# Plain normalised rows in the scatter, and ScalarE's transposed copy ahead of its exponentials

## The chip, the cores and the metric

The kernel runs on one core of one Trainium2 chip. The metric is the device time of one execution in microseconds (us), smaller is better. The engines are named as the profile names them: PE is TensorE (PEld its weight loads), DVE is VectorE, ACT is ScalarE, POOL is GpSimd, SP is the engine that issues most transfers. "L637" is line 637 of the kernel before.

## What is computed

There are 64 sequences of 64 tokens with 128 features, in f32. The steps are:

- A cross-attention with 8 heads. Each sequence's keys are 64 rows of a context (with a rotary embedding) and its own 64 rows; the result is added to x.
- A self-attention with 16 heads of width 8 behind a layer norm; its result is added to x as well.
- A second layer norm, `hn2 = z * g2 + b2`, where z is the plain normalised row. A gate picks one of 8 experts for each token by the largest of 8 logits of hn2. The expert is a two-layer network, 128 to 512 to 128, with a relu.
- The output is the residual plus the chosen expert's row.

## The kernel before

All five engines run hand-written instruction streams that meet at semaphores. Nothing reorders an engine's queue: an instruction that waits holds all behind it.

**First attention.** A software pipeline of slots s = 0 to 63, one sequence each; four slots make a group g. In an even slot PE issues `scores` for sequences s and s+1 (L1183), `p_transposes(s-1)` (L1192), `project_x` for the next group (L1152) and `values(s-1)` (L1202). In an odd slot it issues `project_q`, `p_transposes(s-1)`, `outputs` (L1211), `project_kl`, `values(s-1)`, and in every second pair the key transposes of a later group (L1145). Between them the other engines work for sequence s: DVE takes the row maximum (`row_max`, L825), ACT four exponentials (`exps`, L637), DVE the reciprocal of their sums (`recip`, L853), POOL the product (`normalise`, L511), PE the transposes. The transposed tile `prT` is copied out of the PE's accumulator bank by ACT for odd sequences (`pT_copy_act`, L656) and by DVE for even ones (`pT_copy`, L831). `values` waits for this copy. DVE also computes the rotary embedding (L841, L845), which stands ahead of its `pT_copy` in the queue. In the first pair of slots of a group (s a multiple of 4; called pair A below) POOL has the layer norm's `ln_scale` (L487, L490) ahead of `normalise(s)`. The second pair (pair B) does not have it. The groups from 14 on have no `ln_scale` either, and the last group (s = 60 to 63) has no projections.

**Second attention and gate.** A pipeline of slots s = -6 to 36, one tile of 128 tokens each, two slots to a group. DVE normalises tile t = s-3 into a buffer `hz` (`b_apply`, L964) when POOL's `b_scale` (L562, L564) has the factor. PE transposes `hz` (L1321), ACT copies it with g2 and b2 as per-partition scale and offset into `gT` (L739), PE computes the logits. POOL's `b_affine(t)` multiplies `hz` by g2 (L570) and adds b2 (L573), both into the row `payh(t)`, then adds the first residual to the row's second half `payx(t)` (L576). POOL also expands the keys (`key_blocks`, L552; the scores of the next group wait for it) and, as soon as the positions of a chunk of tiles are known, writes the tiles row by row into expert order with indirect transfers (`scatter`, L598). The scatters have fixed slots: two in each odd slot from s = 15 to 29, three in s = 30 and 31, two in 32, four in 34 and 35, and the last four behind the pipeline.

**Experts.** When all scatters have landed and DVE has worked out each block's expert, 39 blocks of 128 sorted rows are loaded, transposed by PE (L1406), copied by DVE (`hT_copy`, L1082), multiplied with w1, passed through bias and relu (two quarters by ACT, L772, two by DVE, L1088), multiplied with w2, and finished by DVE (L1095, L1100, L1101). Ahead of the first block PE runs 20 matmul records that only keep its clock up (`keep_warm`, L1334).

Of the kernel before, what the change touches and what calls it, by code (L numbers as in the profile page):

```python
# [19 lines left out]
ALU = mybir.AluOpType  # L20
# [3 lines left out]
P = 128  # L24
# [76 lines left out]
def build(nc, kv_rows, x_tiles, consts, rows, cols, proj_w, xo_w, ffn_w, moe_w1, moe_w2, out):  # L101
    with ExitStack() as ctx:
# [76 lines left out]
        hz = [sb(f"hz{i}", [P, D]) for i in range(2)]  # L179
# [148 lines left out]
        b_g = sem("b_g")  # L328
        hn2_ready = sem("hn2_ready")
# [125 lines left out]
        def _(pool):  # L455
# [102 lines left out]
            def b_scale(t, par):  # L558
                pool.wait_ge(b_mv, t + 1)
                wait(pool, b_z, t - 1)  # L560
                apart(pool)
                pool.tensor_scalar(vet[:], mvt[par][:, 1:2], 1.0, EPS, ALU.mult, ALU.add).then_inc(b_ve, 1)  # L562
                pool.wait_ge(b_ve, t + 1)
                pool.tensor_tensor(sct[par][:], vet[:], negh[:, 0:1], ALU.pow).then_inc(b_sc, 1)  # L564

            def b_affine(t, q):
                pool.wait_ge(b_z, t + 1)
                hv = payh(t)
                apart(pool)
                pool.tensor_tensor(hv, hz[q][:], rowb[:, R_G2 * D:(R_G2 + 1) * D], ALU.mult).then_inc(b_g, 1)  # L570
                pool.wait_ge(b_g, t + 1)
                apart(pool)
                pool.tensor_tensor(hv, hv, rowb[:, R_B2 * D:(R_B2 + 1) * D], ALU.add).then_inc(hn2_ready, 1)  # L573

# [3 lines left out]
            def slot2(s, g):  # L578
                even = s % 2 == 0
                if valid(s - 3, TILES):  # L580
                    b_affine(s - 3, (s - 3) % 2)
                if valid(s - 2, TILES):
                    b_scale(s - 2, s % 2)
                if even and valid(g + 1, GROUPS):
                    key_blocks(g + 1, (g + 1) % 2)
# [7 lines left out]
            def scatter(c, t):  # L593

                pool.wait_ge(pos_ready, c + 1)
                pool.wait_ge(hn2_ready, t + 1)
# [27 lines left out]
        def _(act):  # L624
# [48 lines left out]
            def slot(i, j):  # L673
                s, g, jj = UN * i + j, 2 * i + j // GB, j % GB
                if valid(s, B):
                    exps(s, j % 2)
                if j % 2 == 0 and valid(s - 1, B):
                    pT_copy_act(s - 1, 1)
# [107 lines left out]
        def _(dve):  # L786
# [173 lines left out]
            def b_apply(t, par):  # L960
                dve.wait_ge(b_sc, t + 1)
                wait(dve, gT_psum, t - 1)
                wait(dve, b_g, t - 1)
                dve.tensor_scalar(hz[par][:], payx(t, 1)[:, 0, :], mvt[par][:, 0:1], sct[par][:, 0:1],  # L964
# [114 lines left out]
            def hT_copy(n, q):  # L1079
                dve.wait_ge(m_hT_psum, n + 1)  # L1080
                wait(dve, m_1_psum, n - 1)
                dve.tensor_copy(hT[q], bk[0][:, 0:P]).then_inc(m_hT, 1)  # L1082
# [43 lines left out]
        def _(pe):  # L1126
# [192 lines left out]
            def g_transpose(t, q):  # L1319
                pe.wait_ge(b_z, t + 1)  # L1320
                pe.transpose(bk[6][:, 3 * P:4 * P], hz[q][:], ident).then_inc(gT_psum, 1)  # L1321
# [167 lines left out]
```

## Time and profile before

| what | value |
| --- | --- |
| median of 3 runs | 719.4 us (718.61 to 721.8) |
| the profiled execution's own time | 718.58 us |
| its span, first to last instruction | 716.8 us |
| PE busy | 595.7 us, 83% of the span |
| DVE busy | 469.9 us, 66% |
| POOL busy | 371.1 us, 52% |
| ACT busy | 367.2 us, 51% |
| mean granted TensorE clock | 0.969 of full speed |

The profile shows one execution. A row of a timeline has the start in us, the duration in us, the engine, the line, the operation with its output and input, and in brackets how long the engine stood idle before it and what released it. The end of a matmul is modelled, so a busy PE is not PE at its peak. Of the span, 32 to 362 us are the first attention, 380 to 570 us the second, 570 to 599 us the routing and the last scatters, and the rest the experts.

### The profile page before, as it was taken

To read this page: it belongs to the slowest core of one execution; us is meant where nothing else is said; L and a number is where in the kernel's file an instruction comes from. 1 tells how busy PE (TensorE), PEld (TensorE's weight loads), DVE (VectorE), ACT (ScalarE), POOL (GpSimd) and SP (SyncE) were. 2 spreads that over 40 slices of the span, in tenths; PEclk is the share of its full clock that TensorE was granted. 3 is DMA by queue.
4 is the path that set the end of the run, shared out by engine and by line. 5 is a ranking of instruction groups with operands and counts; after the bars stand their busy time and mean duration, and the time that the engine had idled before them with its cause. 6 is when DMAs were issued, how large, how long until landed. Compare 5 with 4: busy or idle time off the path is not lost.

```text
span 716.8 us, 18456 instructions
## 1 busy us (share of the span) xinstructions
PE 595.7 (83%) x5667; PEld 466.8 (65%) x5668; DVE 469.9 (66%) x1287; ACT 367.2 (51%) x1082; POOL 371.1 (52%) x490
## 2 busy tenths in 40 slices
PE   2778888888888888898789999999999749888883
PEld 1566667667766766777655766766676536777772
DVE  1678768767787776776226888688796644554542
ACT  1255555655555556556515776576665403444441
POOL 4255554454545444453133766588785871333332
PEclk9999999999999999999899999999999959999997
DMA  5304434555534359960000000000000112222220
GB/s 173 148 16 179 155 112 116 154 154 154 153 106 113 97 148 264 283 166 1 2 1 2 1 4 2 1 17 32 17 32 17 53 66 78 71 77 59 70 60 9
DMA packets 46328, 60.26 MB, mean 84 GB/s; under 512 B 2612, under 2 KB 41783, under 8 KB 45760
## 3 DMA queue, kind: packets, MB, share of 16 engines
q1 hardware_dynamic: 43488, 53.23, 25.7%
q0 software_dynamic: 2784, 6.32, 2.5%
q8 instruction: 31, 0.51, 0.3%
q14 instruction: 25, 0.20, 0.1%
HBM read 18.23 MB, written 41.77 MB: 84 GB/s over the span
## 4 chain that ended last, share of the span: by engine, by line
PE 49%; DVE 18%; issue 11%; POOL 7%; DVEq 6%; ACT 5%; DMA 1%; SPq 0%; POOLq 0%; ACTq 0%
PE bank L1211 8%; PE bank L1202 7%; PE bank L1152 6%; PE bank L1183 5%; PE bank L1334 5%; DVEq L385 5%; ACT pr L637 3%; PE bank L1280 3%; PE bank L1290 3%; PE bank L1304 2%; PE bank L1192 2%; DVE nmax L825 2%; POOL pr L511 2%; DVE nmax L921 2%; DVE kk_all L1088 2%
## 5 line engine op out<-in xcount | busy, mean ns | idle before, releaser
L637 ACT ACTIVATE pr<-bank,nmax 128x128 f32<-128x128 f32 x256 | 90.5, 369 | 39.4 <-DVE nmax L825 39.4
L1202 PE MATMUL bank<-prT,kvu 128*128 128x256 f32 x256 | 70.9, 400 | 47.5 <-ACT prT L656 46.9
L1152 PE MATMUL bank<-kvT,pw 128*128 128x256 f32 x384 | 102.0, 391 | 2.3 <-ACT qbd_all L645 1.4
L1202 PEld LDWEIGHTS bank<-prT,kvu 128*128 128x128 f32 x256 | 46.6, 193 | 65.3 <-ACT prT L656 59.3
L845 DVE TENSOR_TENSOR rs<-bank,cst 32x512 f32<-32x512 f32 x128 | 87.9, 687 | 1.7
L511 POOL TENSOR_TENSOR pr<-pr,rsum 128x512 f32<-128x512 f32 x64 | 66.6, 1040 | 31.3 <-DVE rsum L853 31.3
L505 POOL TENSOR_TENSOR kk_all<-rc,rs 128x512 f32<-128x512 f32 x32 | 40.6, 1269 | 77.5 <-DVE rs L845 77.5
L825 DVE TENSOR_REDUCE nmax<-bank 128x4 f32<-128x512 f32 x64 | 43.7, 683 | 56.3 <-PE bank L1183 56.2
L616 POOL DMA_INDIRECT out<-qbd_all,ids x39 | 38.3, 983 | 78.0 <-DVE qbd_all L1101 75.1
L1152 PEld LDWEIGHTS bank<-kvT,pw 128*128 128x128 f32 x384 | 70.2, 196 | 11.7 <-ACT qbd_all L645 2.4
L665 ACT ACTIVATE uT<-bank 128x512 f32<-128x512 f32 x64 | 38.3, 598 | 54.9 <-PE bank L1202 54.9
L1211 PE MATMUL bank<-wvo,uT 128*128 128x128 f32 x512 | 63.3, 277 | 0.7 <-ACT uT L665 0.7
L1211 PEld LDWEIGHTS bank<-wvo,uT 128*128 128x128 f32 x512 | 60.3, 193 | 1.6 <-ACT uT L665 1.6
L637 ACT ACTIVATION_READ_ACCUMULATOR pr<-bank,nmax 128x1 f32 x256 | 53.2, 208 | 0.0
L1280 PE MATMUL bank<-kbd,pw 32*64 32x256 f32 x512 | 42.3, 398 | 10.0 <-DVE qbd_all L924 7.7
L772 ACT ACTIVATE kk_all<-bank,colv 128x128 f32<-128x128 f32 x78 | 24.5, 364 | 45.8 <-PE bank L1420 45.8
L650 ACT ACTIVATE kk_all<-bank 128x512 f32<-128x512 f32 x32 | 19.1, 597 | 52.7 <-PE bank L1152 52.7
L1192 PE MATMUL bank<-cst,pr 128*128 128x128 f32 x256 | 41.9, 287 | 4.9 <-POOL pr L511 4.9
L1429 PE MATMUL bank<-w2s,kk_all 128*128 x312 | 44.4, 285 | 1.4 <-DVE qbd_all L1095 1.4
L1082 DVE COPY qbd_all<-bank 128x128 f32<-128x128 f32 x39 | 11.4, 292 | 52.0 <-issue 27.4
L720 ACT ACTIVATE qbd_all<-qbd_all 128x512 f32<-128x512 f32 x64 | 36.7, 621 | 16.3 <-DVE qbd_all L924 15.7
L1420 PE MATMUL bank<-qbd_all,kk_all 128*128 128x128 f32 x312 | 43.9, 284 | 0.2
(150 smaller groups left out, 1342.2 us busy)
## 6 DMA issues: line engine op xcount, KB each, us to landing
sorted_rows<-fillb SPq DMA_DIRECT2D x14, 2441.5 KB, 11.8
kvraw<-kv_rows SPq DMA_DIRECT2D x16, 256.0 KB, 2.8
qbd_all<-sorted_rows SPq DMA_DIRECT2D x27, 128.5 KB, 2.1
x<-x_tiles SPq DMA_DIRECT2D x1, 2048.0 KB, 7.5
w1s<-moe_w SPq DMA_DIRECT2D x1, 2048.0 KB, 7.3
w2s<-moe_w SPq DMA_DIRECT2D x1, 2048.0 KB, 11.8
kk_all<-sorted_rows SPq DMA_DIRECT2D x12, 128.5 KB, 2.1
rowb<-rows SPq DMA_DIRECT2D x1, 1024.0 KB, 7.6
```

The source lines that it names most:

```text
L505: pool.tensor_tensor(kk_x[par][:, 2 * v:2 * v + 2], rc.rearrange("p (a b k) -> p a b k", a=2, b=GB), rs.rearrange("p (a b k) -> p a b k", ...
L511: pool.tensor_tensor(pv, pv, rsum[q][:, 0:PAIRS].rearrange("p (a k) -> p a k", k=1) .to_broadcast([P, PAIRS, P]), ALU.mult).then_inc(p_nor ...
L637: last = act.activation(pr[q][:, p * P:(p + 1) * P], bS[q][:, p * P:(p + 1) * P], ACT.Exp, bias=nmax[q][:, p:p + 1], accum_out=esum[q][:, ...
L825: dve.tensor_reduce(nmax[q][:, 0:PAIRS], bS[q][:].rearrange("p (a k) -> p a k", a=PAIRS), AX.X, ALU.max, negate=True).then_inc(max_done, 1)
L845: last = dve.tensor_tensor(blocks(rs)[to], blocks(bK)[frm], cst[frm, C_SIN:C_SIN + S].rearrange("p (b k) -> p b k", b=1).to_broadcast([32, ...
L1152: last = pe.matmul(out[:, a * GB * S:(a + 1) * GB * S], w[:, p * P:(p + 1) * P], kv.rearrange("p (b k) -> p b k", b=GB)[:, :, first:first ...
L1192: last = pe.transpose(bPT[:, p * P:(p + 1) * P], pr[q][:, p * P:(p + 1) * P], ident)
L1202: last = pe.matmul(uv[:, :, c, :], group(kvu[par], 2 * u + c), pv[:, :, c, :], start=True, stop=True)
L1211: last = pe.matmul(bO[:, 0:D], uT[q][:, k * P:(k + 1) * P], wvo[:, k * D:(k + 1) * D], start=(k == 0), stop=(k == XH - 1))
L1280: last = pe.matmul(bS[r % 2][64 * b:64 * b + 64, part * QUADS * S:(part + 1) * QUADS * S], qT[par][rp, n * S:(n + 1) * S], kbd[par][rp, n ...
L1420: last = pe.matmul(bk[1 + 2 * q + c // 2][:, (c % 2) * P:(c % 2 + 1) * P], w1c[q][:, c * P:(c + 1) * P], hT[q], start=True, stop=True)
L1429: last = pe.matmul(bk[5 + q][:, 0:D], mT[q][:, c * P:(c + 1) * P], w2s[:, bass.ds(e * (FC * D) + c * D, D)], start=(c == 0), stop=(c == FC ...
```

## The change

The change has two parts.

1. `b_apply` writes the plain normalised row straight into `payh(t)`; the buffer `hz` and POOL's two products and sums with g2 and b2 are gone. PE's transpose for the gate reads `payh(t)`. POOL's remaining addition, now `add_x`, is issued behind `b_scale` instead of ahead of it. g2 and b2 are applied in the experts, in DVE's `hT_copy`, which becomes a `tensor_scalar` with two per-partition columns (features lie on the partitions there). Waits that guarded `hz` are removed.
2. In even slots of the first attention ACT issues `pT_copy_act(s-1)` ahead of `exps(s)` instead of behind it.

```diff
@@ POOL, second attention @@
             def b_scale(t, par):
                 pool.wait_ge(b_mv, t + 1)
                 wait(pool, b_z, t - 1)
-                apart(pool)
                 pool.tensor_scalar(vet[:], mvt[par][:, 1:2], 1.0, EPS, ALU.mult, ALU.add).then_inc(b_ve, 1)
...
-            def b_affine(t, q):
+            def add_x(t):
+
                 pool.wait_ge(b_z, t + 1)
-                hv = payh(t)
-                apart(pool)
-                pool.tensor_tensor(hv, hz[q][:], rowb[:, R_G2 * D:(R_G2 + 1) * D], ALU.mult).then_inc(b_g, 1)
-                pool.wait_ge(b_g, t + 1)
-                apart(pool)
-                pool.tensor_tensor(hv, hv, rowb[:, R_B2 * D:(R_B2 + 1) * D], ALU.add).then_inc(hn2_ready, 1)
-
                 rv = payx(t, 1)[:, 0, :]
                 pool.tensor_tensor(rv, rv, x1[:, bass.ts(t, D)], ALU.add).then_inc(res_ready, 1)
 
             def slot2(s, g):
                 even = s % 2 == 0
-                if valid(s - 3, TILES):
-                    b_affine(s - 3, (s - 3) % 2)
                 if valid(s - 2, TILES):
                     b_scale(s - 2, s % 2)
+                if valid(s - 3, TILES):
+                    add_x(s - 3)
...
             def scatter(c, t):
 
                 pool.wait_ge(pos_ready, c + 1)
-                pool.wait_ge(hn2_ready, t + 1)
                 pool.wait_ge(res_ready, t + 1)
@@ ACT, first attention @@
+                if j % 2 == 0 and valid(s - 1, B):
+                    pT_copy_act(s - 1, 1)
                 if valid(s, B):
                     exps(s, j % 2)
-                if j % 2 == 0 and valid(s - 1, B):
-                    pT_copy_act(s - 1, 1)
@@ DVE @@
             def b_apply(t, par):
                 dve.wait_ge(b_sc, t + 1)
-                wait(dve, gT_psum, t - 1)
-                wait(dve, b_g, t - 1)
-                dve.tensor_scalar(hz[par][:], payx(t, 1)[:, 0, :], mvt[par][:, 0:1], sct[par][:, 0:1],
+                dve.tensor_scalar(payh(t), payx(t, 1)[:, 0, :], mvt[par][:, 0:1], sct[par][:, 0:1],
                                   ALU.subtract, ALU.mult).then_inc(b_z, 1)
...
             def hT_copy(n, q):
                 dve.wait_ge(m_hT_psum, n + 1)
                 wait(dve, m_1_psum, n - 1)
-                dve.tensor_copy(hT[q], bk[0][:, 0:P]).then_inc(m_hT, 1)
+                dve.tensor_scalar(hT[q], bk[0][:, 0:P], colv[:, K_G2:K_G2 + 1], colv[:, K_B2:K_B2 + 1], ALU.mult,
+                                  ALU.add).then_inc(m_hT, 1)
@@ PE @@
-                pe.transpose(bk[6][:, 3 * P:4 * P], hz[q][:], ident).then_inc(gT_psum, 1)
+                pe.transpose(bk[6][:, 3 * P:4 * P], payh(t), ident).then_inc(gT_psum, 1)
```

## Rows read from the trace of the kernel before

**Rows 1.** Waits of 50 to 340 us: who waited for whom, total, times, longest
```profile
PE bank L1202 <- ACT prT L656: 40.3, 28, 1.6
```

**Rows 2.** Timeline of a pair B, PE: start, duration, instruction, idle before
```profile
228.96 0.66 PE L1192 MATMUL bank<-cst,pr 128*128 128x128 f32 x4
...
231.87 1.13 PE L1202 MATMUL bank<-prT,kvu 128*128 128x256 f32 x4 [1.39 <-ACT prT L656]
...
236.79 1.03 PE L1202 MATMUL bank<-prT,kvu 128*128 128x256 f32 x4
```

**Rows 3.** Timeline of the same pair, ACT
```profile
229.82 0.37 ACT L637 ACTIVATE pr<-bank,nmax 128x128 f32<-128x128 f32 x1 [1.11 <-DVE nmax L825]
...
231.21 0.61 ACT L656 ACTIVATE prT<-bank 128x512 f32<-128x512 f32 x1
233.04 0.60 ACT L665 ACTIVATE uT<-bank 128x512 f32<-128x512 f32 x1 [1.22 <-PE bank L1202]
233.53 0.36 ACT L637 ACTIVATE pr<-bank,nmax 128x128 f32<-128x128 f32 x1
```

**Rows 4.** Timeline of the same pair, DVE
```profile
235.56 0.69 DVE L831 COPY prT<-bank 128x512 f32<-128x512 f32 x1
```

**Rows 5.** Timeline of a pair A, PE
```profile
244.54 0.66 PE L1192 MATMUL bank<-cst,pr 128*128 128x128 f32 x4 [0.18 <-POOL pr L511]
```

**Rows 6.** Timeline of the pair of s = 60, PE
```profile
344.43 2.08 PE L1202 MATMUL bank<-prT,kvu 128*128 128x256 f32 x4 [2.25 <-ACT prT L656]
346.30 1.06 PE L1192 MATMUL bank<-cst,pr 128*128 128x128 f32 x4
```

**Rows 7.** Timeline of the same pair, POOL
```profile
344.18 1.04 POOL L511 TENSOR_TENSOR pr<-pr,rsum 128x512 f32<-128x512 f32 x1 [3.56 <-DVE rsum L853]
```

**Rows 8.** Stretches: from:to, length, PE busy, granted clock, DMA share, GB/s
```profile
345.00:346.00 1.00, 1.00 (x4) 0.50 0.00 0
```

**Rows 9.** Timeline, PE's attention transposes of slots 7, 11, 13, 19, 21, 27
```profile
421.14 1.04 PE L1290 MATMUL bank<-cst,qbd_all 128*128 128x128 f32 x8
...
443.06 1.04 PE L1290 MATMUL bank<-cst,qbd_all 128*128 128x128 f32 x8
...
458.94 1.04 PE L1290 MATMUL bank<-cst,qbd_all 128*128 128x128 f32 x8
...
493.27 1.04 PE L1290 MATMUL bank<-cst,qbd_all 128*128 128x128 f32 x8
...
507.36 1.04 PE L1290 MATMUL bank<-cst,qbd_all 128*128 128x128 f32 x8
...
541.90 1.75 PE L1290 MATMUL bank<-cst,qbd_all 128*128 128x128 f32 x8
```

**Rows 10.** Timeline of slot 26 to 27, PE's next scores
```profile
540.29 0.66 PE L1280 MATMUL bank<-kbd,pw 32*64 32x256 f32 x8 [0.78 <-issue]
```

**Rows 11.** Stretch of the second attention: PE, PEld, DVE, ACT, POOL busy
```profile
380.00:560.00 180.00, 168.90 (x2265) 122.19 (x2268) 147.78 (x393) 114.60 (x251) 127.68 (x221) 0.98 0.04 13
```

**Rows 12.** Timeline of slot 31, POOL
```profile
566.74 0.47 POOL L570 TENSOR_TENSOR pay<-hz,rowb 128x128 f32<-128x128 f32 x1
...
567.78 0.48 POOL L576 TENSOR_TENSOR pay<-pay,x 128x128 f32<-128x128 f32 x1
568.35 0.19 POOL L562 TENSOR_SCALAR vet<-mvt 128x1 f32<-128x1 f32 x1
```

**Rows 13.** Timeline of slot 34, DVE
```profile
580.33 0.35 DVE L964 TENSOR_SCALAR hz<-pay,mvt,sct 128x128 f32<-128x128 f32 x1 [2.40 <-POOL sct L564]
```

**Rows 14.** Timeline ahead of the experts, PE
```profile
587.39 11.74 PE L1334 MATMUL bank<-w1s,cst 128*128 128x512 f32 x20
```

**Rows 15.** Timeline of one expert block, DVE
```profile
640.78 0.29 DVE L1082 COPY qbd_all<-bank 128x128 f32<-128x128 f32 x1 [1.15 <-PE bank L1420]
641.01 0.61 DVE L1088 TENSOR_SCALAR kk_all<-bank,colv 128x128 f32<-128x128 f32 x2
641.54 0.28 DVE L1095 TENSOR_TENSOR qbd_all<-bank,rowb 128x128 f32<-128x128 f32 x1
```

More of the change, by code:

```diff
@@ L178, in build @@
         gT = [sb(f"gT{i}", [P, P]) for i in range(2)]
-        hz = [sb(f"hz{i}", [P, D]) for i in range(2)]
         lg = sb("lg", [P, TILES * E])
@@ L327, in build @@
         b_z = sem("b_z")
-        b_g = sem("b_g")
-        hn2_ready = sem("hn2_ready")
         res_ready = sem("res_ready")
```

## The prediction, made before the changed kernel ran

> **What bounds the kernel now.** I read the table of busy shares first, which only says that PE leads and that no engine is full; then the busy times by stretch, the list of waits for each stage, and last the timelines of single slots, engine by engine. Those decide, because each stage has another limit.
>
> In the first attention PE waits in one place above all: for ACT's copy of prT, 40.3 us in 28 waits, some 1.4 us each, once in every pair of slots [rows 1]. The reader should see in a pair B why: the transposes end at 228.96 + 0.66 = 229.62, but ACT begins its exponentials at 229.82 and comes to the copy only at 231.21, so that `values` start at 231.87 [rows 2, 3]. That is the wait that the new order attacks. What matters is who is late next.
>
> In the second attention PE is busy 168.9 of 180 us, so 11.1 us of idle time are all there is to win without shortening PE's own work [rows 11]. From slot 13 on the pairs of slots become longer than before, and the timeline shows POOL without a gap in them; PE then waits 0.78 us for the expanded keys [rows 9, 10]. In the last slots POOL alone sets the pace: DVE waits 2.40 us for the last tile's factor [rows 13]. Behind it stand the last logits, the counts, PE's 20 keep-warm records of 11.74 us [rows 14] and the first expert block, one after the other.
>
> In the experts DVE's queue sets the pace: the chain of waits runs along it, block after block.
>
> **First attention, pair B (and the two pairs of group 14).** The copy can start 0.04 us after the transposes, at 229.66; that is the lag that the copy of uT shows behind `values` (231.87 + 1.13 = 233.00, start at 233.04). The next ACT instruction starts 0.49 us after such a copy, 233.04 to 233.53 [rows 2, 3]. So the exponentials start at 229.66 + 0.49 = 230.15 instead of 229.82, 0.33 later. `values` of the odd sequence move forward by about 1.5 us, out of the path. But all that hangs on the exponentials moves back by 0.33: the reciprocal, the second row maximum behind it, the rotary embedding behind that, and DVE's own copy of prT at the end of that queue, from 235.56 to 235.89. It takes 0.69, so the even sequence's `values` can start at 235.89 + 0.69 + 0.06 = 236.64 [rows 4]. They start at 236.79 now [rows 2]. PE gives back 1.39 us at the first wait and gets a new one here; the pair gains 0.15 us, not 1.4. With 14 pairs B from s = 2 to 54 and the pairs of s = 56 and 58, it is 16 x 0.15 = 2.4 us. Bounds: DVE's copy has 0.54 us of slack now (236.25 to 236.79). Were the exponentials delayed by the copy's whole 0.61 plus the lag, to 230.27, 0.45 late, 0.03 a pair would be left; were they not delayed at all, PE would be bound by its own queue and the pair would gain about 0.5. For 16 pairs: 0.5 to 8 us. I take 0.15 because both rows it needs are of this very pair.
>
> **First attention, pair A.** Here the even sequence's transposes already wait for POOL's `normalise`, which stands behind `ln_scale` in POOL's queue, by 0.18 us [rows 5]. That chain hangs on DVE's statistics, not on ACT, and is not touched. `values` of the odd sequence move forward, the idle time of 1.4 us moves behind them and joins the 0.18. Worth nothing, in 15 pairs; what hides the gain is POOL's chain.
>
> **The last two pairs, s = 60 and 62.** Neither rotary embedding nor `ln_scale` is left. `normalise` ends at 344.18 + 1.04 = 345.22 and would end 0.33 later, at 345.55; the transposes that need it could start at 345.60 instead of 346.30 [rows 6, 7]. That is 0.7 each, 1.4 us.
>
> **Second attention, slots 13 to 28.** Two pairs of slots took 443.06 - 421.14 = 21.92 us before the scatters, 10.96 a pair. Slots 13 to 19 took 34.33 and 21 to 27 took 34.54, three pairs each, 1.45 and 1.66 over 3 x 10.96 [rows 9]. POOL loses L570 and L573 of each tile: from the start of L570 to that of L576, 567.78 - 566.74 = 1.04 us, 2.1 us a pair [rows 12]. That is four times the excess of 0.5 a pair, so POOL drops out of the bound and the pairs fall back to PE and DVE: 3.1 us. Bounds: 0, if DVE's additional work makes these pairs longer; 6, if the pairs also lose what PE still waits in the ones before and the drop of clock at slot 27 goes (its transposes took 1.75 us instead of 1.04, just behind the 0.78 us wait) [rows 9, 10]. In the slots with the one-hot rows and the ranks (11 to 13, 19 to 21, 27 to 29) POOL waits, and nothing is gained.
>
> **The last slots.** POOL's slot 30 starts with `b_scale(28)`, which waits for DVE's mean and variance, so that it gains nothing: its addition, moved behind, only fills less of the wait. Slots 31, 32 and 33 are back to back on POOL, and each loses 1.04 us. In slot 33 `add_x` also leaves the way of the last `b_scale`: 568.35 - 567.78 = 0.57, of which I keep 0.5 [rows 12]. So the last factor comes 3 x 1.04 + 0.5 = 3.6 us earlier, and with it DVE's last `b_apply` at 580.33 [rows 13], the logits, the counts and the start of keep_warm. The four scatters behind it and the last four start earlier by the same, so keep_warm and the rows' arrival keep their distance. Bounds: 2 (two slots only, as DVE's own work comes due) to 5.
>
> **Experts.** `hT_copy` becomes a tensor_scalar out of the accumulator bank. DVE's copy holds the queue 641.01 - 640.78 = 0.23 us, each tensor_scalar of the same shape and source (641.54 - 641.01) / 2 = 0.265 [rows 15]. The difference, 0.03, times 39 blocks is 1.2 us on the path. Bounds: 0 to 2.5 (twice this, for the second column).
> The row gives nearly the same speed. The Trainium skill (VectorE: DVE Perf Modes, Why PSUM operands drop a tier) has the reason: with an operand in the accumulator memory an f32 instruction runs at the plain rate whichever it is. By that rule alone the term would be 0 and the sum 708.1; the trace agrees to within 0.03 us an instruction.
>
> **The sum.** -2.4 - 1.4 - 3.1 - 3.6 + 1.2 = -9.3 us. Against the profiled execution's 718.6 that is 709.3. It lies 0.8 under the median of the three runs, within their spread, so I leave the number.
>
> **The rivals.**
>
> 1. *The new wait eats the old one.* The exponentials start more than 0.54 us late in pairs B, beyond DVE's slack. For it: the slack is as thin as the copy itself (0.61). Against: in the timeline ACT is idle for 1.11 us ahead of them. At 0.15 us lost in place of 0.15 won, 16 pairs give +2.4, and the sum is 718.6 - 4.5 = 714.1.
> 2. *PE's clock falls in pairs A; slower.* Behind an idle stretch of 2.25 us at s = 60 PE went on at a granted clock of 0.50, the lower of its two levels, and `values` took 2.08 instead of 1.13 us [rows 6, 8]; behind those of 1.4 to 1.6 us in 28 pairs it did not. Pair A's idle time would lie in one piece of 1.8 to 2.1 us behind the change, just between. One such drop costs what that pair shows: half speed from 344.4 to about 347.6, 1.6 us. In all 15 pairs it is +24, minus 9.3: 733. It decides from 6 pairs on. Against it: busy matmuls of full width stand on both sides here, while at s = 60 there are only small ones.
> 3. *POOL was only filling its queue.* The longer pairs come from DVE and the scatters' transfers, and removing POOL's work gives nothing but half of the tail: 718.6 - 3.8 - 1.8 + 1.2 = 714.2, or 716 with rival 1.
> 4. *The whole wait is returned.* If neither DVE nor POOL is late next, the 40 us of [rows 1] come back and the time is near 670. Against: the two chains above.
> 5. *More than the sum in the second attention*: 6 instead of 3.1, 5 instead of 3.6, and 0.3 a pair in pairs B: 702.
>
> **How the numbers follow.** Forecast 0.58 (704.5 to 713.5), rival 1 0.12, rival 2 0.10, rival 3 0.08, rival 4 0.03, rival 5 0.09. A measurement of this kernel tells about 0.5% (3.6 us) from no change, so "faster" means under 715.8. Forecast, rivals 1, 3 (mostly), 4 and 5 lie there: 0.80. "Same" gets the rest of 1 and 3 and a few drops of clock: 0.11; "slower" is rival 2: 0.09. The range leaves out rival 4 and most of rival 2 and ends at 702 and 717.5.
>
> **What would show it.** In the profile after: `values` of odd sequences without a wait for ACT; a new wait of 0.5 us of PE's L1202 for DVE's copy in pairs B and a longer one, near 2 us, of L1192 for POOL in pairs A; pairs A as long as before; the attention's end 3.8 us earlier. Pairs of slots from 13 on at 11.0 us, no wait of the scores for the keys, POOL with gaps; the last `b_apply` some 10 us earlier in all, and expert blocks 0.03 us longer. I am wrong if granted clocks of 0.5 show between 50 and 340 us, if `normalise` in pairs A moves, or if hT_copy holds DVE by more than 0.06 us more.

## The result, and the profile after

The changed kernel takes 716.36 us, the median of 20 runs (711.68 to 730.58), against 719.13 us for the kernel before in the same comparison. The ratio of the two is 0.9944, with a 95% interval of 0.9921 to 0.9968: about 4.0 us faster. The forecast was 9.3 us. The profiled execution spans 713.2 us where the one of before spans 716.8, 3.6 us less, so its timeline can be read for the whole of the difference. Over all 20 executions the means lie only 1.0 us apart, 719.9 against 720.9. In some executions of nearly every kernel here (8 of these 20 of the changed kernel, 3 of the 20 of the one before) PE's clock falls several times in the second attention, which costs 7 to 13 us; the ratios leave these executions out, where they hold a median up only the ratio is given below, and the profiles of rows_only, pool_swap, swap_old, dve_early, fold, ts_one and the two filler kernels are of such executions, so that of these only other stages are read.

The stages, by their first instructions, before and after:

| stretch | before, us | after, us | difference | forecast |
|---|---|---|---|---|
| start to the attention transposes of slot 0 | 384.03 | 386.20 | +2.2 | -3.8 |
| slot 0 to slot 31 | 181.99 | 176.82 | -5.2 | -3.1 |
| slot 31 to keep_warm | 21.37 | 17.89 | -3.5 | -3.6 |
| keep_warm to the first rows transpose | 11.58 | 11.44 | -0.1 | 0 |
| experts, to the end of the span | 117.83 | 120.85 | +3.0 | +1.2 |
| sum | 716.8 | 713.2 | -3.6 | -9.3 |

Three of the five forecasts missed, and the two attentions missed in opposite directions.

**First attention.** Here are the waits of 50 to 340 us after the change: who waited for whom, the total, how often, the longest.

```profile
PE bank L1180 <- POOL pr L508: 35.5, 28, 1.9
...
PE bank L1190 <- DVE prT L820: 4.3, 15, 0.3
```

The 40.3 us that `values` waited for ACT [rows 1] are gone. In their place PE's transposes wait 35.5 us for POOL and `values` wait 4.3 us for DVE: 39.8 us in all, so almost the same sum stands under other names. A pair B of the changed kernel, PE's rows first and ACT's behind them:

```profile
230.13 1.10 PE L1171 MATMUL bank<-kk_all,qbd_all 64*64 64x128 f32 x32
231.16 0.66 PE L1180 MATMUL bank<-cst,pr 128*128 128x128 f32 x4
...
235.23 0.66 PE L1180 MATMUL bank<-cst,pr 128*128 128x128 f32 x4 [0.73 <-POOL pr L508]
...
238.83 1.13 PE L1190 MATMUL bank<-prT,kvu 128*128 128x256 f32 x4 [0.29 <-DVE prT L820]
...
240.33 1.10 PE L1171 MATMUL bank<-kk_all,qbd_all 64*64 64x128 f32 x32
```

```profile
231.86 0.60 ACT L645 ACTIVATE prT<-bank 128x512 f32<-128x512 f32 x1 [0.94 <-PE bank L1180]
232.35 0.36 ACT L626 ACTIVATE pr<-bank,nmax 128x128 f32<-128x128 f32 x1
```

`values` of the even sequence start 238.83 - 230.13 = 8.70 us behind the pair's scores. Before it was 236.79 [rows 2] less the scores at 227.93, 8.86. That is the 0.15 us forecast, by the chain forecast. But the next scores come after 10.20 us, where they came after 10.25 or 10.26: the `values` that had to wait last 1.13 us and those that had not 1.03 [rows 2], and of 0.16 us only about 0.06 reach the next pair. The transposes at 235.23 wait 0.73 us for POOL's `normalise` as well, which delays nothing further but was not in the forecast.

A pair A, and the same place in an earlier pair:

```profile
246.68 0.66 PE L1180 MATMUL bank<-cst,pr 128*128 128x128 f32 x4 [1.90 <-POOL pr L508]
...
249.82 1.03 PE L1190 MATMUL bank<-prT,kvu 128*128 128x256 f32 x4
```

```profile
80.21 0.66 PE L1180 MATMUL bank<-cst,pr 128*128 128x128 f32 x4 [1.92 <-POOL pr L508]
80.70 3.04 PE L1199 MATMUL bank<-wvo,uT 128*128 128x128 f32 x16
83.54 1.63 PE L1140 MATMUL bank<-kvT,pw 128*128 128x256 f32 x4
```

The wait for `normalise` is 1.9 us in one piece, as foretold, and the pair is as long as before (10.45 against 10.46). In one pair of the execution, however, PE went on at half its clock behind it: 3.04 and 1.63 us for what takes 1.95 and 1.03. That pair was 12.13 us long, where the same pair took 10.48 before. In the last pairs it happened twice more:

```profile
347.36 0.95 PE L1180 MATMUL bank<-cst,pr 128*128 128x128 f32 x4 [1.59 <-POOL pr L508]
348.11 3.33 PE L1199 MATMUL bank<-wvo,uT 128*128 128x128 f32 x16
...
357.33 0.69 PE L1180 MATMUL bank<-cst,pr 128*128 128x128 f32 x4 [1.59 <-POOL pr L508]
357.82 3.58 PE L1199 MATMUL bank<-wvo,uT 128*128 128x128 f32 x16
```

The granted clocks of these stretches (from:to, length, busy of PE, PEld, DVE, ACT, POOL, then the clock):

```profile
80.00:84.00 4.00, 3.79 (x22) 3.70 (x23) 3.91 (x7) 0.47 (x1) 2.15 (x3) 0.67 0.00 0
347.00:350.00 3.00, 2.64 (x13) 2.64 (x14) 0.78 (x2) 1.32 (x8) 1.10 (x2) 0.60 0.00 0
357.00:360.00 3.00, 2.67 (x15) 2.67 (x16) 0.78 (x2) 1.30 (x8) 1.31 (x2) 0.64 0.00 0
```

Means of 0.60 to 0.67 over 3 or 4 us are the lower level, 0.50, for most of them. The profile of before had such drops in the same last pairs [rows 8], and none from 50 to 340 us.

A drop stands in the first pair too. PE of the changed kernel there, and its clock behind the wait:

```profile
38.11 1.11 PE L1180 MATMUL bank<-cst,pr 128*128 128x128 f32 x4 [3.29 <-POOL pr L508]
39.01 1.91 PE L1140 MATMUL bank<-kvT,pw 128*128 128x256 f32 x4
```

```profile
38.00:40.00 2.00, 1.89 (x7) 1.72 (x8) 1.94 (x4) 0.06 (x1) 0.54 (x2) 0.50 0.00 0
```

and PE of the kernel before, where the slow stretch lies ahead of the wait, in `project_x`, and costs nothing:

```profile
33.60 3.60 PE L1152 MATMUL bank<-kvT,pw 128*128 128x256 f32 x8
38.87 0.66 PE L1192 MATMUL bank<-cst,pr 128*128 128x128 f32 x4 [1.67 <-POOL pr L511]
```

The first two pairs took 21.5 us for 19.8.

**Second attention.** PE's attention transposes of slots 11, 13, 19, 21, 27 and 31, and the wait that slot 21 holds:

```profile
444.91 1.04 PE L1278 MATMUL bank<-cst,qbd_all 128*128 128x128 f32 x8
...
458.96 1.04 PE L1278 MATMUL bank<-cst,qbd_all 128*128 128x128 f32 x8
...
492.84 1.04 PE L1278 MATMUL bank<-cst,qbd_all 128*128 128x128 f32 x8
...
506.85 1.04 PE L1278 MATMUL bank<-cst,qbd_all 128*128 128x128 f32 x8
...
511.64 0.66 PE L1268 MATMUL bank<-kbd,pw 32*64 32x256 f32 x8 [0.89 <-DVE qbd_all L913]
...
540.42 1.04 PE L1278 MATMUL bank<-cst,qbd_all 128*128 128x128 f32 x8
...
563.02 1.04 PE L1278 MATMUL bank<-cst,qbd_all 128*128 128x128 f32 x8
```

Slots 13 to 19 take 33.88 us for 34.33 and slots 21 to 27 33.57 for 34.54 [rows 9]: 1.4 us, not 3.1. Four of these six pairs are now 10.9 to 11.2 us long, as forecast. The other two, the first of each three, hold DVE's `positions`; PE waits there for DVE's subtraction (L913), and they took 11.70 us for 11.56; before, PE waited 0.74 and 0.75 us for the same instruction there, so DVE paced them already. Of the rest of the 5.2 us, 0.4 is spread over other slots, and 3.4 are two drops of PE's clock that the profile of before had and this one has not: at slot 12 (1.92 us for these transposes at 450.13; slots 11 to 13 lose 1.8 us) and at slot 27 (1.75 us [rows 9]; slots 27 to 29 lose 1.5). The drops come and go between kernels: act_only, with POOL's old work, has the one at slot 27 and not the one at 12, and plain_copy, with the new, has one at slot 30. So these 3.4 us are not POOL's work by itself.

**The last slots.** DVE's last `b_apply` and PE's keep_warm:

```profile
573.73 0.44 DVE L951 TENSOR_SCALAR pay<-pay,mvt,sct 128x128 f32<-128x128 f32 x1 [1.59 <-POOL sct L560]
```

```profile
580.91 11.60 PE L1322 MATMUL bank<-w1s,cst 128*128 128x512 f32 x20
```

From slot 31 to `b_apply` it is 10.71 us, where it was 580.33 - 566.02 = 14.31 [rows 13]: 3.6, the forecast. keep_warm and the arrival of the rows follow at the same distance [rows 14].

**Experts.** The two groups of DVE's instructions (count, busy time, mean ns):

```profile
L1076 DVE TENSOR_SCALAR kk_all<-bank,colv 128x128 f32<-128x128 f32 x78 | 23.4, 342 | 1.8 <-PE bank L1417 1.2 <-PE bank L1408 0.6
L1069 DVE TENSOR_SCALAR qbd_all<-bank,colv 128x128 f32<-128x128 f32 x37 | 15.2, 410 | 46.6 <-PE bank L1408 25.7 <-issue 20.9
```

`hT_copy` takes 0.41 us, where the copy took 0.29 [rows 15], and holds DVE's queue for 0.33 us instead of 0.23. From one layer-2 start to the next it is 2.82 us, where it was 2.73. I had taken the rectifier's instruction (L1076, 0.34 us) as the nearest row. It is of the same kind and shape, but it has one operand per partition, and this one has two. (An operand per partition is a column with one value for each of the 128 partitions.)

### The profile page after: what moved, and what is told of

Read it like the earlier page. It is cut to its first block, busy times and chain, and to the rows that moved or that the text cites. A ratio compares the mean times of both kernels' runs of the same rounds, so it can differ in the third digit from the quotient of the medians.

```text
span 713.2 us, 18301 instructions
## 1 busy us (share of the span) xinstructions
PE 598.4 (84%) x5667; PEld 464.4 (65%) x5668; DVE 470.8 (66%) x1287; ACT 366.3 (51%) x1082; POOL 342.4 (48%) x426
## 4 chain that ended last, share of the span: by engine, by line
PE 43%; DVE 25%; issue 13%; DVEq 7%; POOL 5%; ACT 4%; DMA 1%; SPq 0%; POOLq 0%; ACTq 0%
PE bank L1322 5%; DVE rs L834 5%; PE bank L1171 5%; PE bank L1190 5%; PE bank L1199 5%; DVEq L382 4%; ACT pr L626 4%; PE bank L1292 3%; PE bank L1180 3%; PE bank L1268 3%; PE bank L1278 3%; POOL pr L508 2%; PE bank L1140 2%; DVE kk_all L1076 2%; DVE prT L820 2%
## 5 line engine op out<-in xcount | busy, mean ns | idle before, releaser
L1199 PE MATMUL bank<-wvo,uT 128*128 128x128 f32 x512 | 66.6, 286 | 0.7 <-ACT uT L654 0.7
L1180 PEld LDWEIGHTS bank<-cst,pr 128*128 128x128 f32 x256 | 27.3, 142 | 61.0 <-POOL pr L508 55.5
L1199 PEld LDWEIGHTS bank<-wvo,uT 128*128 128x128 f32 x512 | 63.7, 203 | 1.1 <-ACT uT L654 1.1
L1069 DVE TENSOR_SCALAR qbd_all<-bank,colv 128x128 f32<-128x128 f32 x39 | 16.0, 410 | 52.8 <-PE bank L1408 25.7
```

Of the source, the lines that this page charges most:

```text
L1180: last = pe.transpose(bPT[:, p * P:(p + 1) * P], pr[q][:, p * P:(p + 1) * P], ident)
L1199: last = pe.matmul(bO[:, 0:D], uT[q][:, k * P:(k + 1) * P], wvo[:, k * D:(k + 1) * D], start=(k == 0), stop=(k == XH - 1))
```

## The experiments

Each kernel was timed in turn with the kernel before on its chip, in five rounds unless it says otherwise. "of before" is the ratio to that kernel; 0.001 of it is 0.72 us.

**The change in its parts: act_only, rows_only, ts_only, plain_copy.** act_only is the kernel before with ACT's new order alone:

```diff
+                if j % 2 == 0 and valid(s - 1, B):
+                    pT_copy_act(s - 1, 1)
                 if valid(s, B):
                     exps(s, j % 2)
-                if j % 2 == 0 and valid(s - 1, B):
-                    pT_copy_act(s - 1, 1)
```

> The kernel before with ACT's copy of prT ahead of its exponentials in even slots, nothing else. The prediction's theory: 3.8 us faster (pairs B 0.15 us shorter each, the last two pairs 0.7). Theory after the result, from the trace of the changed kernel: pairs B only 0.05 us shorter, pairs A the same, and single drops of PE's clock in pairs A and at the start that cost 1.6 us each, so between 1 us faster and 3 us slower. Rival: all of the measured gain of 4 us comes from this part, then 4 us faster.

Measured: 1.0016 of before (0.9962 to 1.0069). rows_only is the changed kernel with the old order of ACT, the same diff turned round.

> The changed kernel with ACT's old order in the first attention: the part with the plain rows alone. The prediction: 3.1 + 3.6 - 1.2 = 5.5 us faster than before. Theory after the result: last slots 3.6, slots 13 to 28 1.4, one or two clock drops less (0 to 3), experts 3.0 slower: 2 to 5 us faster. If ACT's order had cost time in the full change, this kernel is faster than the full change by 1 to 3 us.

Measured: 0.9930 (0.9908 to 0.9951), 5.0 us less than before. ts_only is the kernel before with the new `hT_copy` alone (scale and offset then come in twice):

```diff
-                dve.tensor_copy(hT[q], bk[0][:, 0:P]).then_inc(m_hT, 1)
+                dve.tensor_scalar(hT[q], bk[0][:, 0:P], colv[:, K_G2:K_G2 + 1], colv[:, K_B2:K_B2 + 1], ALU.mult,
+                                  ALU.add).then_inc(m_hT, 1)
```

> The kernel before with hT_copy as a tensor_scalar with both columns (g2 and b2 are then applied twice, so its output is not the reference's). The prediction: 1.2 us slower. Theory after the result: each instruction holds DVE 0.10 us longer, 0.33 instead of 0.23, and 39 blocks give 3 to 4 us slower. Rival, an instruction off the path: no change.

Measured: 1.0049 (1.0030 to 1.0068), 3.5 us more. plain_copy is the changed kernel with the same diff turned round.

> The changed kernel with hT_copy as the plain copy (g2 and b2 are left out in the experts, so its output is not the reference's). The prediction: 1.2 us faster than the full change, 6 to 8 faster than before. Theory after the result: 3 to 4 us faster than the full change, 7 faster than before.

Measured: 0.9894 (0.9872 to 0.9917), 7.6 us less than before and 3.6 less than the changed kernel.

So the instruction costs 3.5 us by itself and 3.6 us inside the change. POOL's part is rows_only less ts_only, 8.5 us, where the forecast had 6.7; the 8.5 hold the two vanished drops of clock as well. The new order of ACT, forecast at 3.8 us, shows no gain: the interval of act_only runs from 2.7 us less to 5.0 more, and the changed kernel is 1.0 us above rows_only. Its sign stays open, for of the five executions behind act_only's ratio three took 715.5 to 716.4 us, about 3 less than the kernel before, and two 724.6 and 725.7. The two terms that missed to the bad side are named by this: ACT's order and the instruction.

**What the instruction's price is made of: ts_one, ts_imm.** One execution each, of 726.58 and 713.13 us, from which only rows are used.

```diff
-                dve.tensor_scalar(hT[q], bk[0][:, 0:P], colv[:, K_G2:K_G2 + 1], colv[:, K_B2:K_B2 + 1], ALU.mult,
-                                  ALU.add).then_inc(m_hT, 1)
+                # ts_one
+                dve.tensor_scalar(hT[q], bk[0][:, 0:P], colv[:, K_G2:K_G2 + 1], 0.0, ALU.mult,
+                                  ALU.add).then_inc(m_hT, 1)
+                # ts_imm
+                dve.tensor_scalar(hT[q], bk[0][:, 0:P], 1.0, 0.0, ALU.mult, ALU.add).then_inc(m_hT, 1)
```

> The changed kernel, but hT_copy takes one operand per partition only, the scale; the offset is left out (a constant 0 instead). If each operand per partition costs something, hT_copy holds DVE's queue 0.265 us (as the rectifier's instructions, which have one), its record some 0.34 us: a gain of 2.5 us in the experts. If one alone costs as much as two: 0.33 us, no gain. If the second arithmetic step is what costs: 0.33 here too.

> The changed kernel, but hT_copy multiplies by the constant 1 and adds the constant 0; scale and offset are left out. If operands per partition are what costs, its time is that of the plain copy: 0.29 us long, 0.23 us of DVE's queue. If the second arithmetic step or the form of instruction costs: 0.33 us as with both operands.

The groups of this instruction, ts_one:

```profile
L1069 DVE TENSOR_SCALAR qbd_all<-bank,colv 128x128 f32<-128x128 f32 x39 | 13.7, 350 | 51.5 <-PE bank L1408 25.6 <-issue 20.9 <-PE bank L1394 5.0
```

and ts_imm:

```profile
L1069 DVE TENSOR_SCALAR qbd_all<-bank 128x128 f32<-128x128 f32 x38 | 11.1, 291 | 47.0 <-issue 30.4 <-PE bank L1407 15.9 <-PE bank L1393 0.7
```

The same instruction takes 291 ns with two constants, 350 with one operand per partition, 410 with two. The plain copy takes 292. Each such operand makes the instruction 0.06 us longer, and the arithmetic costs nothing. What the blocks pay is the time for which the instruction holds DVE's queue, from its start to the next one's: 0.23, 0.27 and 0.33 us in the same order, and the pitch of the blocks follows with 2.73, 2.76 and 2.82. So the first operand costs 0.03 us of the queue, as the prediction had it from the rectifier's row, and the second 0.06, twice as much. This settles the term: it should have been priced with two operands, and the bound of 2.5 us, twice the first operand's price, was too low for the same reason. The Trainium skill (VectorE: DVE Perf Modes, Why PSUM operands drop a tier) gives copy and tensor_scalar one rate out of the accumulator memory; by that rule the term is 0. ts_imm agrees, with 291 against 292 ns; the 0.12 us come with the operands. Whether they would grow with the size is not shown, as all these instructions have one size.

**Who is late next in pairs A: pool_swap, swap_old.** POOL does `normalise` ahead of `ln_scale` in the one slot in four where both fall due:

```diff
+                if jj == 0 and valid(s, B):
+                    normalise(s, j % 2)
                 if jj == 0 and valid(g + 2, GROUPS):
                     ln_scale(g + 2, j // GB)
 ...
-                if valid(s, B):
+                if jj != 0 and valid(s, B):
                     normalise(s, j % 2)
```

> The changed kernel, and in its first attention POOL's normalise stands ahead of ln_scale where both fall due (one slot in four, pair A). Theory (POOL's ln_scale chain is what holds PE in pairs A): the transposes start at the end of normalise, 1.3 us earlier, the 1.90 us wait for POOL becomes about 0.55, and the values behind are then bound by DVE's copy of prT: 0.6 to 0.7 us per pair A, 15 pairs, 9 to 10 us: about 706 where the changed kernel has 716.4. Rival (DVE's chain of reciprocal and rotary embedding is the bound in pairs A already): same time, 716. Rival (clock): the idle time in pairs A is split and a drop of PE's clock appears or vanishes somewhere, plus or minus 2 us.

Measured: 706.22 us (703.75 to 721.19), 0.9820 (0.9795 to 0.9845). Pairs A took 9.76 or 9.84 us where the changed kernel's take 10.35 or 10.46, 0.6 us in each of the 13 pairs A behind the first, 7.9 us in all, and pairs B 10.20 in both. (There are 14 pairs A with `ln_scale`, s = 0 to 52, and not the 15 of the prediction.) The long pair and the drop at s = 60 of the changed kernel are not in its profile either. PE in a pair A of pool_swap:

```profile
247.55 0.66 PE L1182 MATMUL bank<-cst,pr 128*128 128x128 f32 x4 [0.74 <-POOL pr L508]
248.05 1.95 PE L1201 MATMUL bank<-wvo,uT 128*128 128x128 f32 x16
249.83 1.03 PE L1142 MATMUL bank<-kvT,pw 128*128 128x256 f32 x4
251.15 1.13 PE L1192 MATMUL bank<-prT,kvu 128*128 128x256 f32 x4 [0.28 <-DVE prT L822]
```

What PE waits for is now DVE's copy, as in pairs B. So `ln_scale` was what held pairs A, and DVE's copy stood 0.6 us behind it. swap_old is the same with ACT's old order.

> As pool_swap, but with ACT's old order (exps ahead of its copy). If the new ACT order is worth something only once ln_scale is out of the way, this kernel gains at most 0.2 us x 15 = 3 us over the changed kernel with the old order (714.4), so 711.5 to 714.5, and stays 5 us or more above pool_swap. Rival (the order of ACT is worth nothing in any surroundings): this kernel and pool_swap are equal within 1.5 us.

Measured: 0.9866 (0.9833 to 0.9898). That is 4.6 us below rows_only, more than the 3 at most that I gave it: its pairs A took 9.82 or 10.06 us, 0.4 to 0.5 less than those of before. POOL's chain cost the kernel before already, and more than the 0.18 us of wait that [rows 5] shows: the transposes of that pair start 6.36 us behind its scores, those of swap_old 6.02, 0.34 earlier. A wait is counted from the modelled end of the matmul ahead of it and so can come out too short. The two kernels differ by 3.3 us, less than the 5 that I expected at least, but ACT's order does pay once `ln_scale` is out of the way: 0.06 us in each pair B, 0.06 and 0.22 in pairs A. The same edit shows no gain or one of 3 us, by what is late next.

**DVE's copy earlier: dve_early.** On top of pool_swap:

```diff
-                if valid(g + 1, GROUPS):
-                    rope(2 * (g + 1) + jj // 2, j % 2)
+                if even and valid(g + 1, GROUPS):
+                    rope(2 * (g + 1) + jj // 2, 0)
                 if not even and valid(s - 1, B):
                     pT_copy(s - 1, 0)
                 if not even and valid(s, B):
                     recip(s, 1)
+                if not even and valid(g + 1, GROUPS):
+                    rope(2 * (g + 1) + jj // 2, 1)
```

and `normalise` ahead of `rope_add` on POOL.

> As pool_swap, and in odd slots DVE does its copy of prT and the reciprocal ahead of the second half of the rotary embedding, and POOL does normalise ahead of the sum of the rotary embedding. Theory (behind ln_scale, DVE's copy is what is late next, in pairs A and in pairs B): values start up to 1.4 us earlier; PE's own queue sets pairs A (about 9.2 us) and B loses its 0.29 us wait but gets a new one of the scores for the rotary embedding's sum, 0.3 to 0.8 us. Sum: 5 to 9 us below pool_swap. Rival: the sum of the rotary embedding comes too late for the next group's scores and takes all of it back: equal to pool_swap within 2 us.

Measured: 0.9870 (0.9841 to 0.9900), 3.6 us above pool_swap. Pairs A took 9.20 to 9.28 us, PE's own queue, as the theory had it; every other pair took 10.93 to 11.03. PE in one of those:

```profile
255.37 1.10 PE L1175 MATMUL bank<-kk_all,qbd_all 64*64 64x128 f32 x32 [0.73 <-POOL kk_all L502]
```

Two pairs together took 20.2 us, against 20.0 for pool_swap. The rival won: the sum of the rotary embedding now comes too late for the next group's scores and takes all of it back, and 3 us more. Of the two orders pool_swap's is the better.

**The clock in the one-piece wait: filler, filler_plain.** PE does one more matmul of 512 columns inside the wait of 1.9 us, into the bank that the transposes then overwrite:

```diff
             def p_transposes(s, q, fill):
+                if fill:
+                    wait(pe, pT_done, s)
+                    pe.matmul(bPT[:], ident, wvo[:, 0:512], start=True, stop=True)
                 pe.wait_ge(p_norm, s + 1)
 ...
-                    p_transposes(s - 1, (j - 1) % 2)
+                    p_transposes(s - 1, (j - 1) % 2, jj == 1)
```

> The changed kernel, and in each pair A PE does one more matmul of 512 columns (its result is overwritten by the transposes) inside the 1.90 us in which it waits for normalise. It costs no time where it stands: the transposes still start with the end of normalise. Theory (rival 2 of the prediction in a small form: the idle time in one piece lets PE's clock fall, in about one pair A of each execution, and that pair becomes 12.1 us long): no pair A above 10.5 us, all granted clocks between 50 and 330 us at 1.00, 1.65 us less. Rival (the drops are not the idle time's): one pair of 12.1 us again.

> As filler, with hT_copy a plain copy (scale and offset of the rows are left out). A second execution in which to look for the long pair: plain_copy had one at 238 us. Theory: none, and 1.65 us less than plain_copy (710.7). Rival: one again, 710 to 711.

Measured: 0.9906 (0.9811 to 1.0001) and 0.9817 (0.9730 to 0.9904). Only two executions of each count in these two ratios, so they prove little; the timelines say more. PE in the last pairs of filler:

```profile
343.35 1.13 PE L1193 MATMUL bank<-prT,kvu 128*128 128x256 f32 x4 [0.69 <-ACT prT L645]
344.32 1.02 PE L1179 MATMUL bank<-wvo,cst 128*128 128x512 f32 x2
346.08 0.66 PE L1183 MATMUL bank<-cst,pr 128*128 128x128 f32 x4 [0.74 <-POOL pr L508]
346.58 1.95 PE L1202 MATMUL bank<-wvo,uT 128*128 128x128 f32 x16
```

and its stretch of 50 to 340 us:

```profile
50.00:340.00 290.00, 261.66 (x2226) 208.12 (x2224) 212.65 (x483) 166.60 (x603) 143.89 (x137) 1.00 0.54 146
```

In neither kernel is there a pair above 10.5 us or a clock below 1.00 from 50 to 360 us, and the pair of s = 60 takes 8.34 us where the changed kernel takes 9.97. But how much of this is the filler's doing? Seven profiles have the new order and the bare wait of 1.9 us. The long pair stands in five of them: in the changed kernel, hT_act and ts_imm in the very same pair, which starts at 74 or 75 us, in plain_copy at 238, in fold at 156. It is not in act_only and ts_one. It is in none of before, rows_only, ts_only and swap_old, whose waits are split, and in none of pool_swap, dve_early and best, whose waits are shorter. So the 1.9 us wait and the drop do go together, and rival 2 of the prediction is real, in one pair rather than in all. That the filler removes the drop is not shown: two of the seven profiles without it have none either. The last pairs say nothing for it, since plain_copy and fold take 8.34 us there without a filler. And in the first pair of filler PE's clock fell behind the matmul all the same, where a wait of 2.44 us was left.

From the first scores to slot 0 filler takes 348.61 us, the changed kernel 354.41 and the kernel before 351.50: with fewer drops the new order's attention is 2.9 us shorter than before instead of 2.9 longer. Not all of that is the order's: most of it is the two drops that the kernel before has in its last pairs and filler has not.

**A way around the instruction: fold.** The copy is plain again; the scale goes into ACT's copy of the layer-1 weights, and the offset's share of the layer-1 bias is computed once, ahead of the experts:

```diff
-                act.activation(w1c[q][:], w1s[:, bass.ds(e * F, F)], ACT.Copy).then_inc(m_w1, 1)
+                act.activation(w1c[q][:], w1s[:, bass.ds(e * F, F)], ACT.Identity,
+                               scale=colv[:, K_G2:K_G2 + 1]).then_inc(m_w1, 1)
 ...
-            for n in range(10):
+            for m in range(E * FC):
+                last = pe.matmul(bk[4][:, m:m + 1], w1s[:, m * P:(m + 1) * P], colv[:, K_B2:K_B2 + 1],
+                                 start=True, stop=True)
+            last.then_inc(mb_psum, 1)
+            for n in range(3):
                 keep_warm(n % 2, F)
```

> The changed kernel, but scale and offset are not applied in hT_copy: it is a plain copy, the scale goes into ACT's copy of the first layer's weights, and the offset's share of the first layer's bias is computed once by 32 narrow matmuls in the place of 7 of the 10 keep-warm ones. Theory (hT_copy's two operands per partition cost 0.10 us on DVE's queue in each block): the experts lose 3.0 to 3.9 us, about 712.5 to 713.5, as with the plain copy alone (3.6 less than the changed kernel). Rival (the narrow matmuls let PE's clock fall ahead of the experts, or ACT's scaled copy holds the first layer): 716 or more.

Measured: 0.9987 (0.9951 to 1.0023), 3 us worse than the changed kernel. The blocks have the pitch of the plain copy, 2.73 us, so the first half of the theory holds. But this is what PE did ahead of them:

```profile
593.90 13.79 PE L1395 MATMUL bank<-colv,w1s 128*128 128x1 f32 x64
607.56 4.27 PE L1329 MATMUL bank<-w1s,cst 128*128 128x512 f32 x6
```

```profile
594.00:600.00 6.00, 6.00 (x30) 6.00 (x29) 5.22 (x24) 0.00 (x0) 4.05 (x4) 0.50 0.24 83
```

32 matmuls of one column (64 records) took 13.79 us at a granted clock of 0.50 throughout: 0.43 us each. They did not make the clock fall, since it was 0.50 from 584 us on. They did not bring it back either, while in the changed kernel the clock is 1.00 from 587 us on, 6 us into keep_warm. The first expert block started 17.8 us after the counts instead of 11.4. The rival won, by 6.3 us lost for 3.6 gained.

**The work given to the other engine: hT_act, best.** ACT applies scale and offset as it empties the bank, and DVE has nothing of hT:

```diff
+            def hT_copy(n, q):
+                act.wait_ge(m_hT_psum, n + 1)
+                wait(act, m_1_psum, n - 1)
+                act.activation(hT[q], bk[0][:, 0:P], ACT.Identity, scale=colv[:, K_G2:K_G2 + 1],
+                               bias=colv[:, K_B2:K_B2 + 1]).then_inc(m_hT, 1)
 ...
                     w1_copy(n + 1, 1 - q, e1)
+                    hT_copy(n + 1, 1 - q)
```

> The changed kernel, with hT's scale and offset applied by ACT as it leaves the accumulator bank (an Identity activation with scale and bias, as gT's copy has it), and nothing of hT on DVE. Theory (DVE's queue paces the expert blocks, and hT_copy holds 0.33 us of each): a block of 2.82 us loses at least the 0.10 us that the two operands cost and at most the whole 0.33, until PE (some 2.3 us busy a block) or ACT (0.63 + 0.63 + about 0.45) sets the pace: 39 blocks, 4 to 13 us: 703.5 to 712.5 where the changed kernel has 716.4. Rival (the copy's latency from PE's transpose to the next layer's matmul is what counts, and ACT's 0.45 is longer than DVE's 0.41, behind its copy of the weights in addition): 716 or more.

Measured: 0.9846 (0.9805 to 0.9887), 7.0 us below the changed kernel. A block of hT_act (PE, ACT, DVE in one timeline):

```profile
641.15 0.27 PE L1394 MATMUL bank<-cst,qbd_all 128*128 128x128 f32 x1
...
641.17 0.63 ACT L755 ACTIVATE kk_all<-w1s 128x512 f32 x1 [0.30 <-issue]
...
641.71 0.44 ACT L760 ACTIVATE qbd_all<-bank,colv 128x128 f32<-128x128 f32 x1
642.33 0.61 DVE L1078 TENSOR_SCALAR kk_all<-bank,colv 128x128 f32<-128x128 f32 x2 [1.82 <-PE bank L1408]
642.47 0.63 ACT L767 ACTIVATE kk_all<-bank,colv 128x128 f32<-128x128 f32 x2 [0.32 <-PE bank L1408]
```

ACT's version takes 0.44 to 0.46 us, a little more than DVE's 0.41, and yet the pitch falls from 2.82 to 2.61 us: what counted was not the length of this instruction but that DVE's queue paces the blocks. An operand per partition has a price on ACT too. These are two groups of the kernel before, the copies of oT and gT, with the same function, shape and source; gT's has a scale and an offset per partition, oT's an offset alone:

```profile
L739 ACT ACTIVATE gT<-bank,colv 128x128 f32<-128x128 f32 x32 | 14.5, 452 | 10.0 <-PE bank L1321 10.0
...
L733 ACT ACTIVATE oT<-bank,colv 128x128 f32<-128x128 f32 x32 | 11.8, 368 | 36.5 <-PE bank L1311 25.6 <-issue 10.8
```

The second operand costs 84 ns. The Trainium skill (ScalarE: Activation LUTs, What ACT_TABLE_LOAD costs) puts each such operand at about 93 ns, and these rows nearly agree.

The kernel called best is the changed one with pool_swap's and hT_act's edits.

> The changed kernel with both changes: normalise ahead of ln_scale (pool_swap) and hT's copy on ACT (hT_act). The two lie in different stages and should add: pool_swap's 706.2 less what hT_act gains: 693 to 702.5. Rival (one of them is taken back): 706.

Measured: 698.78 us, the median of 6 (696.00 to 713.61), 0.9716 (0.9685 to 0.9747): 20.4 us below the kernel before and 16.4 below the changed kernel. The two edits add, 8.9 + 7.0 = 15.9. Its profile has pairs of 9.76, 9.84 and 10.20 us in the first attention, no drop from 50 to 340 us, and blocks of 2.60 us.

## Why the prediction missed

The direction held, the size did not: 4.0 us for 9.3. By the steps of the prediction:

- **First attention, pair B.** The mechanism held up to `values`: exponentials 0.33 us later, `values` 0.16 earlier, a new wait for DVE. Only about 0.06 of the 0.15 reached the next pair, since PE's first instruction behind a wait is 0.1 us longer. Forecast 2.4, measured 0.9 over all pairs up to s = 56, the drop left out. The wait was 0.29 us, not 0.5, and a wait of the transposes for POOL, 0.73 us, had been left out.
- **Pair A.** Worth nothing, as forecast, and for the reason given. pool_swap shows the reason and that it was the larger prize: 8.9 us, of which the shorter pairs are 7.9. Rival 2 was priced as a drop in all 15 pairs; it came in one (+1.65).
- **The last two pairs.** The first step that failed. The term of 1.4 us, from the transposes at 345.60 instead of 346.30, was read across a drop of PE's clock: in [rows 6] `values` last 2.08 us and the transposes stand at 346.30 because of it. swap_old shows the same pair in the old order, with the same wait of 2.25 us and no drop: 8.61 us. pool_swap and filler have it in the new order without a drop: 8.34. So the order is worth 0.27 us there, and 1.07 of the 9.68 us of before was the clock. In the changed kernel the drop falls on the outputs and costs 9.97 - 8.34 = 1.63. From s = 60 to slot 0: -1.4 forecast, +0.4 measured.
- **Second attention.** 1.4 us for 3.1: the excess was read over six pairs together and put down to POOL alone. Two of the six were DVE's, by `positions`, and didn't move. A gain of 3.4 us came from two drops of clock that vanished. I had named one of them, as a bound. That the stage came out better than forecast was luck: in the profile these 3.4 us are nearly the whole net gain of 3.6, and the drops in the first attention are the same kind of chance the other way.
- **The last slots.** 3.6 us, right to 0.1.
- **Experts.** The other step that failed, by 1.8 us: +3.0 for +1.2, outside the bounds (0 to 2.5). The price of 0.03 us was taken from an instruction of the same name, shape and source that has one operand per partition fewer; the queue was held 0.10 us longer, since the second operand costs twice the first.

In sum, against the forecast: the first attention 6.0 us worse (1.65 the drop in a pair A, 1.8 the last two pairs, 1.5 pairs B, 1.0 the start), experts 1.8 worse, second attention 2.1 better. Two of the three signs that the prediction gave for being wrong came: granted clocks of 0.50 between 50 and 340 us, and hT_copy holding DVE by more than 0.06 us more. The start is a drop of clock as well: the first scores came 0.7 us earlier than before, but the first two pairs took 1.8 us more, as PE's clock fell behind its first long wait and not ahead of it. ts_only, which has ACT's old order, has such a drop, a shorter one, behind the same wait of 3.29 us (first two pairs 20.4 us), and plain_copy, with the new order, does not (19.7). So I do not count it as the change's. Why the drop comes in one pair A and not in its neighbours, which have the same wait, is open. The three profiles with the long pair at 74 or 75 us are those whose first two pairs took 21.5 us or more, which ties the two drops together but does not explain them.

## What to carry to other kernels

When a wait of a critical engine is taken away, compute the next arrival of every producer in that slot, and if one stands less than the saved time behind, change it in the same edit: here one swap on POOL's queue turned an order of ACT's that showed no gain into 3 us and gave 9 us in all with it. Price an instruction by a row with the same number of operands per partition, and by how long it holds its queue, and ask whether the engine that paces the stage must do it at all. Where waits are merged into one piece, look for halved clocks in that very place, and take a pair without a drop as the measure: a gain read across one is part clock.

## What was not expected of the hardware

- Out of the accumulator memory a VectorE instruction of 128 x 128 f32 takes 291 ns as tensor_scalar with constants and 292 as copy, and about 60 ns more for each operand per partition: 350 with one, 410 with two. It holds the queue 0.23, 0.27 and 0.33 us.
- On ScalarE, at the same shape and source, a second operand per partition made an activation 452 ns long instead of 368.
- PE's clock fell to the lower level behind a wait of 1.9 us in one of 14 like pairs of an execution, in five of seven profiles, three times in the same pair, and cost 1.65 us. With a 1.02 us matmul inside the wait two profiles have no such drop, too few to show a cure.
- 32 matmuls of one column ran at a granted clock of 0.50 from first to last: 13.79 us.
